# Output projection tile by tile with resident weights, and the expert stage by halves of 512 tokens

**Profiler page.** The page is one execution under the profiler, slowest core; times in us unless marked ns, Lnnn a source line. Parts: engine busy times, 40 slices in busy tenths (PEclk is TensorE's granted clock), DMA queues, the critical chain, the costliest instruction groups (busy, mean ns, idle before and its releaser), DMA issues.

```text
span 3045.0 us, 61050 instructions
## 1 busy us (share of the span) xinstructions
PE 2739.9 (90%) x18414; PEld 1993.9 (65%) x18414; DVE 1592.6 (52%) x3002; ACT 1106.6 (36%) x2141; POOL 1277.4 (42%) x962
## 2 busy tenths in 40 slices
PE   5999999988799999997978999999798899999978
PEld 5876655684777555576577755658658675565954
DVE  4466677151646677614174666751426467774242
ACT  2213555315211455522421145552242125555133
POOL 4233555415332355641523245564242325556224
PEclk9999999999999999998999999999899999999989
DMA  4243221246524222115643322212563332221267
GB/s 147 70 136 82 55 53 28 71 120 229 199 86 131 71 55 54 35 63 157 225 174 113 110 59 54 54 42 70 177 235 129 123 122 51 54 50 32 70 201 252
DMA packets 194117, 322.69 MB, mean 106 GB/s; under 512 B 19088, under 2 KB 103056, under 8 KB 193360
## 3 DMA queue, kind: packets, MB, share of 16 engines
q1 hardware_dynamic: 172560, 245.49, 27.1%
q0 software_dynamic: 21312, 74.20, 7.2%
HBM read 209.51 MB, written 110.10 MB: 105 GB/s over the span
## 4 chain that ended last, share of the span: by engine, by line
PE 73%; DVE 9%; issue 7%; DMA 5%; POOL 3%; ACT 2%; SPq 1%; DVEq 1%; POOLq 0%; ACTq 0%
PE ps L1249 11%; PE ps L1102 10%; PE ps L1121 10%; PE ps L1162 10%; PE ps L1181 9%; PE ps L1190 5%; PE ps L1286 4%; PE ps L1296 4%; PE ps L1086 3%; PE ps L1126 2%; PE ps L1055 2%; DVE work L897 1%; ACT work L698 1%; PE ps L1034 1%; POOL attn L506 1%
## 5 line engine op out<-in xcount | busy, mean ns | idle before, releaser
L911 DVE TENSOR_REDUCE mx<-ps 128x1 f32<-128x512 f32 (+3 forms) x1216 | 740.9, 653 | 411.4 <-PE ps L1126 270.5
L698 ACT ACTIVATE work<-ps 128x512 f32<-128x512 f32 (+3 forms) x1536 | 656.8, 496 | 601.8 <-PE ps L1162 512.0
L1162 PE MATMUL ps<-ring,kst 98*128 98x512 f32 (+3 forms) x1536 | 526.8, 385 | 24.3 <-ACT work L698 21.7
L1121 PE MATMUL ps<-kst,ring 96*128 96x512 f32 (+3 forms) x1536 | 499.1, 373 | 31.3 <-DMA kst<-qk_dram 21.1
L1102 PE MATMUL ps<-x_hi,ring 128*128 128x512 f32 x1280 | 410.3, 402 | 22.4 <-POOL attn L506 22.4
L1162 PEld LDWEIGHTS ps<-ring,kst 98*128 98x128 f32 x1536 | 276.5, 191 | 168.7 <-ACT work L698 97.3
L1249 PE MATMUL ps<-ring,x_hi 128*128 128x256 f32 x2048 | 374.4, 284 | 0.0
L465 POOL TENSOR_TENSOR ring<-raw,ring 128x1024 fp32r<-128x1024 f32 x80 | 190.0, 2383 | 436.5 <-ACT ring L625 436.4
L1121 PEld LDWEIGHTS ps<-kst,ring 96*128 96x128 f32 x1536 | 280.3, 193 | 133.1 <-issue 58.6
L523 POOL TENSOR_SCALAR_AFFINE_SELECT work<-work 128x512 f32<-128x512 f32 x256 | 162.0, 634 | 432.2 <-ACT work L698 432.2
L1181 PE MATMUL ps<-work,vg 128*32 128x512 f32 (+3 forms) x3072 | 305.6, 517 | 38.3 <-DVE attn L941 21.6
(11 more groups left out here) (108 smaller groups left out, 3487.8 us busy)
## 6 DMA issues: line engine op xcount, KB each, us to landing
raw<-chunks_dram SPq DMA_DIRECT2D x118, 512.0 KB, 3.8
ring<-qk_dram SPq DMA_DIRECT2D x192, 256.0 KB, 4.2
qk_dram<-r_hi SPq DMA_DIRECT2D x80, 256.0 KB, 2.1
qk_dram<-attn SPq DMA_DIRECT2D x80, 256.0 KB, 2.5
y_dram<-x_hi SPq DMA_DIRECT2D x32, 512.0 KB, 3.3
y_dram<-x_lo SPq DMA_DIRECT2D x32, 512.0 KB, 4.8
x_hi<-z_dram SPq DMA_DIRECT2D x16, 1024.0 KB, 9.2
out_dram<-h SPq DMA_DIRECT2D x32, 512.0 KB, 7.3
```

The source lines that it names most:

```text
L698: act.activation(work[:, n % 3, j, 0:w], ps[:, S_BANKS[(GQ * n + j) % 3], 0:w], ACT.Exp, scale=SCALE).then_inc(e_set, 1)
L911: v.tensor_reduce(out=mx[:, 1 - u, j:j + heads, qt, kh], in_=bank[:, 0:heads * w].rearrange("p (j n) -> p j n", j=heads), axis=AX_X, op=AL ...
L1121: last = mm_(bank[:, w * j:w * j + w], ring[0:96, 4 * (1 - u) + j0 + j, P * qt:P * qt + P], kst[0:96, 1 - u, H * kh:H * kh + w], start=Tru ...
L1162: mm_(ps[:, S_BANKS[(GQ * n + j) % 3], 0:w], kst[0:98, u, P * kt:P * kt + P], ring[0:98, 4 * u + j, q0:q0 + w], start=True, stop=True).the ...
```

**Old kernel.**

| what | value |
|---|---|
| time, median of 3 | 3045.74 us (3045.44 to 3047.36) |
| the profiled execution: its time, its span | 3046.75 us, 3045.0 us |
| TensorE matmuls busy | 2739.9 us (90%) |
| VectorE, ScalarE, GpSimd busy | 1592.6 (52%), 1106.6 (36%), 1277.4 us (42%) |
| granted TensorE clock, mean | 0.959 |
| granted clock 640 to 660, 680 to 690, 700 to 710 us | 1.00, 0.50, 1.00 |
| TensorE waits at the first expert matmul (L1286) for gathered rows | 61.6 us in total, longest 15.5 |
| transposes of one tile (L1034), at 653 us | 0.87 us |
| chain at the batch boundary: store of h, then gather of h | 7.80 us from 774.09, 8.38 us from 782.77 |

**Reference program.**

```python
h = weight[x] + 2 * sum(A[x * m] @ Bm for three (A, Bm, m))
a = attention(layernorm(h))          # per batch of 1024 tokens
h = h + a @ Wo.T                     # the output projection, 1024 x 1024
t = layernorm(h)[:, perm].reshape(tokens, 16, 64)
t = gelu(einsum('bhd,hdm->bhm', t, up))      # 64 -> 256 for each of 16 experts
t = einsum('bhm,hmd->bhd', t, down)          # 256 -> 64
h = h + t.reshape(tokens, 1024)[:, argsort(perm)]
```

**Patch.** The output projection keeps blocks 1 to 3 resident (block 2 in the places of the keys, of r_hi and of a_own) and, after block 0 for all tiles, does blocks 1, 2, 3 of one tile after the other. The second layer norm follows tile by tile. y_dram and z_dram are split in two by tokens: rows are stored, gathered, run through the experts, scattered and read back by halves of 512 tokens, and the last tile's transposes stand within the expert stage. d_out has four places of 512 tokens. The final transposes of tiles 0 to 2 stand within the last expert stages, with the adding and the storing of these tiles; 3 to 7 stay behind the embeddings.

```diff
...
+OUT = [(0, t) for t in range(T)] + [(n, t) for t in range(T - 2) for n in (1, 2, 3)]
+OUT += [(1, T - 2), (1, T - 1), (2, T - 2), (3, T - 2), (2, T - 1), (3, T - 1)]
+NOUT = len(OUT)
+NST = FH
+TURNS = [(2, t) for t in range(1, T - 1)] + [(3, T - 1)]
+W_SLOT = [0, 1, 2, 3, None, None, 0, 1, 2, 3, 0, 1]
+PAIRS = [pp for pp in range(FH // 2)] + [(pp + FH // 4) % (FH // 2) for pp in range(FH // 2)]
+F_BANKS = [6] * 4 + [0, 6] * 2
...
-        y_dram = nc.dram_tensor("y_dram", (2 * D, S), F32, kind="Internal").ap()
-        z_dram = nc.dram_tensor("z_dram", (D, S), F32, kind="Internal").ap()
+        y_dram = [nc.dram_tensor(f"y_dram{x}", (2 * D, H), F32, kind="Internal").ap() for x in range(2)]
+        z_dram = [nc.dram_tensor(f"z_dram{x}", (D, H), F32, kind="Internal").ap() for x in range(2)]
...
+        def wide(c):
+            if c == 20:
+                return kst[:, 0, :], kst[:, 1, :]
+            if c == 21:
+                return r_hi[:].rearrange("p u n -> p (u n)"), a_own[:]
+            return hi(W_SLOT[c - C_O]), lo(W_SLOT[c - C_O])
+        def gathered_in(hf, hh):
+            return (x_lo if hh < KT else x_hi)[:, hh % KT, H * hf:H * hf + H]
...
+                def z_cols(hf):
+                    for u in range(4):
+                        gate(z_out[u], b * 64 + 32 * hf + 32)
+                    for x in (2 * hf, 2 * hf + 1):
+                        cols = slice(2 * P * (x % 2), 2 * P * (x % 2) + 2 * P)
+                        sp.dma_start(z_sb[:, :, 2 * P * x:2 * P * x + 2 * P],
+                                     z_dram[hf][:, cols].rearrange("(k p) n -> p k n", p=P)).then_inc(z_in[x], 16)
+                def store_rows(t):
+                    gate(f_set, b * T + t + 3)
+                    sp.dma_start(out[bass.ds((b * T + t) * P, P), :], h[:, t, :]).then_inc(stored[t // 2], 16)
+                for t in range(4):
+                    y_rows(t)
...
-                for c in range(C_M):
+                for t in range(4, T):
+                    y_rows(t)
+                for c in range(2):
                     load_chunk(b + 1, c, c % 2)
-                gate(y_out, (b + 1) * (32 * T))
-                for u in range(2):
-                    gate(z_out[u], (b + 1) * (16 * FH // 4))
-                for x in range(4):
-                    cols = slice(2 * P * x, 2 * P * x + 2 * P)
-                    sp.dma_start(z_sb[:, :, cols], z_dram[:, cols].rearrange("(k p) n -> p k n", p=P)).then_inc(z_in[x], 16)
-                for t in range(T):
-                    gate(f_set, b * T + t + 3)
-                    sp.dma_start(out[bass.ds((b * T + t) * P, P), :], h[:, t, :]).then_inc(stored[t // 2], 16)
+                z_cols(0)
+                for c in range(2, 4):
+                    load_chunk(b + 1, c, c % 2)
+                for t in range(3):
+                    store_rows(t)
+                for c in range(4, C_M):
+                    load_chunk(b + 1, c, c % 2)
+                z_cols(1)
+                for t in range(3, T):
+                    store_rows(t)
...
+                def gather(hf, hh):
+                    pool.indirect_dma_start(f32(gathered_in(hf, hh)), None, y_dram[hf],
+                                            bass.IndirectOffsetOnAxis(ap=pu[:, hh:hh + 1], axis=0)).then_inc(t_in[8 * hf + PAIRS[8 * hf:].index(hh // 2)], 16)
...
-                for pp in range(FH // 2):
-                    for hh in (2 * pp, 2 * pp + 1):
-                        if hh + 4 < FH:
-                            gate(up_ps, (b * (FH // 2) + pp) * 4 + 3 + hh % 2)
-                            gather(hh + 4)
-                    if 2 <= pp < 6:
-                        lora_rows(pp - 2)
-                    for c in {3: (0,), 5: (1,), 6: (2,), 7: (3,)}.get(pp, ()):
+                for x in range(2):
+                    for hh in range(8 * x, 8 * x + 8):
+                        gather(0, hh)
+                    for c in (C_U + 2 * x, C_U + 2 * x + 1):
+                        wide_lo(c)
+                for st in range(NST):
+                    hf, pp = st // 8, PAIRS[st]
+                    if st == 3:
+                        gate(y_out[1], (b + 1) * 128)
+                    if 3 <= st < 7:
+                        for pp1 in PAIRS[8 + 2 * (st - 3):10 + 2 * (st - 3)]:
+                            for hh in (2 * pp1, 2 * pp1 + 1):
+                                gather(1, hh)
+                    if 8 <= st < 12:
+                        lora_rows(st - 8)
+                    for c in {11: (0,), 13: (1,), 14: (2,), 15: (3,)}.get(st, ()):
                         first_lo(b + 1, c)
-                    gate(dn_set, (b * (FH // 2) + pp + 1) * 2 + 4)
-                    pool.indirect_dma_start(z_dram, bass.IndirectOffsetOnAxis(ap=pd[:, pp:pp + 1], axis=0),
-                                            d_out[:, pp % 2, :], None).then_inc(z_out[pp % 2], 16)
+                    gate(dn_set, b * NST + st + 1 + 4)
+                    pool.indirect_dma_start(z_dram[hf], bass.IndirectOffsetOnAxis(ap=pd[:, pp:pp + 1], axis=0),
+                                            d_out[:, st % 4, :], None).then_inc(z_out[st % 4], 16)
...
+                for c in range(18, 22):
+                    wide_hi(c)
+                gate(op_ps, b * NOUT + T)
+                for c in range(22, C_U):
+                    wide_hi(c)
                 ln = b * 2 + 1
...
+                for t in range(T):
+                    if t == T - 2:
+                        gate(op_ps, b * NOUT + OUT.index((1, T - 1)) + 1)
+                        for c in range(C_U, C_U + 2):
+                            wide_hi(c)
+                    if t >= 1:
+                        stream_hi(ln, t - 1, 4 + 2 * ((t - 1) % 2))
+                    root(ln, t)
+                gate(op_ps, (b + 1) * NOUT)
+                for st in range(NST):
...
+                def layernorm_tile(ln, t):
+                    tile_stats(ln, t, 0)
+                    tile_stats(ln, t, 1)
+                    if t == T - 1:
+                        stream_lo(ln, t - 1, 4 + 2 * ((t - 1) % 2))
+                    tile_mean(ln, t)
+                    tile_var(ln, t)
+                    for step in range(4):
+                        newton(ln, t, step)
...
+                for i in range(T):
+                    add_output(i)
+                for i in range(T, NOUT):
+                    n, t = OUT[i]
+                    if n == 3 and 1 <= t < T - 1:
+                        stream_lo(b * 2 + 1, t - 1, 4 + 2 * ((t - 1) % 2))
+                    add_output(i)
+                    if n == 3:
+                        gate(op_set, b * NOUT + i + 1 + 8)
+                        layernorm_tile(b * 2 + 1, t)
+                for st in range(NST):
+                    downward_out(st)
+                    if st == 0:
+                        stream_lo(b * 2 + 1, T - 1, 4 + 2 * ((T - 1) % 2))
+                    if 12 <= st < 15:
+                        add_final(st - 12)
+                    if st >= 14:
+                        lora_lo(b + 1, st - 14)
+                for t in range(3, T):
+                    add_final(t)
...
+                for i, (n, t) in enumerate(OUT):
+                    if n == 0 and t == 4:
+                        pe.wait_ge(o_lo, (b + 1) * (2 * NKV) + 2)
+                    if t == 0:
+                        pe.wait_ge(w_lo, b * NCHUNK + C_O + n * 2 + 2 + 2)
+                    output(i)
+                    if (n, t) in TURNS:
+                        if t == 1:
+                            pe.wait_ge(op_set, b * NOUT + T + 8)
+                        turn_stream(b * 2 + 1, t - 1, 4 + 2 * ((t - 1) % 2), 2, y[:, (t - 1) % 2, :])
...
+                def up(st):
+                    hf, pp = st // 8, PAIRS[st]
+                    pe.wait_ge(t_in[st], (b + 1) * 32)
                     for e in range(2):
                         hh = 2 * pp + e
                         if hf == 0 and hh % 4 == 0:
                             pe.wait_ge(w_lo, b * NCHUNK + C_U + hh // 4 + 1 + 2)
...
-                for pp in range(FH // 2):
-                    up(pp, 0)
-                    if pp:
-                        downward(pp - 1, 1)
-                    up(pp, 1)
-                    downward(pp, 0)
+                def final(t):
+                    if t % 2 == 0:
+                        pe.wait_ge(z_in[t // 2], (b + 1) * 16)
+                    pe.wait_ge(f_set, b * T + t + (2 if t < 4 else 1))
+                    if t == 0:
+                        pe.wait_ge(y_lo, (b * 2 + 2) * T + 2)
+                    for k in range(KT):
+                        last = nc.tensor.transpose(ps[:, F_BANKS[t] + k // 4, P * (k % 4):P * (k % 4) + P], z_sb[:, k, P * t:P * t + P], ident[:])
+                    last.then_inc(f_ps, 1)
+                for st in range(NST):
+                    up(st)
+                    if st:
+                        downward(st - 1)
+                    if st == 1:
```

(166 more changed lines are left out.)

25 lines of the change are left out of this document (8 added, 17 removed).

**Forecast.** TensorE, 90% busy, was taken to bound the kernel, so only its idle stretches could be won. The terms, 100 + 30 + 4 - 8 = 126 us, were to give 2918 us, 8 times in 10 between 2885 and 2965 us.

**Effect.** New time over old: 0.9872, so faster.

The changed kernel took 3009.99 us (median of 4, 3001.59 to 3013.36) against 3046.55 us for the kernel before; the ratio is 0.9872, with a 95% interval of 0.9847 to 0.9896. It is 1.3% faster, less than the 2% from which a change is called faster here: some 37 us where 128 us had been forecast.

What follows compares the result with a forecast made beforehand.

Steps and rivals of the forecast that it cites:

- Layer norm, store and gather go beneath the output matmuls, 25 us a batch: Between last output tile and experts: 36.3 us shrink to 11 (four transposes, 7 us of waits); 100 us in four batches.
- The expert stage keeps its length, but for a wait of 2 us for the reload: In the expert stage, the first final tile waits in TensorE's order for a late reload: 2 us per batch, 8 lost.
- GpSimd as the danger: Expert stage: indirect issues rise from 32 to 56 a batch; if pacing it, 35 us lost per batch, 3060 us; called unlikely.
- The boundary gets 10 us shorter: Between batches, the next embedding follows the last final tile by 2 us instead of 12: 10 us, three times.
- 4 us at the end: After the last batch's experts, moving final tiles and first h stores into the expert stage saves 4 us once.

**Why the prediction was wrong.**

It forecast 2918 us, in a range of 2885 to 2965 us, and the kernel took 3010 us. The direction was right; of the 128 us forecast 37 came. **The main cause: the expert stage, which now starts 23 us a batch earlier, grew from 66 to 84 us, because ScalarE and GpSimd reach their parts of it too late in their own program order.** With eight low-rank gathers issued ahead of the stage, a copy of ScalarE moved behind two Gelus and the last tile's square root left out, the stage took 69 us and the kernel 2948 us, 62 us less than the changed kernel; as a square root is missing there, this is an account of the time and not a version to use. The terms of the forecast add up to 126 us, which would be 2920 us; the 2 us up to the 2918 us stated come from no term. Step by step:

- *Layer norm, store and gather go beneath the output matmuls, 25 us a batch.* The mechanism held, and from the first matmul of the output projection to the first expert matmul the trace shows 100.2 us instead of 123.1 to 123.6, so 23 us. That the number came so near is in part luck. The forecast took 36.3 us between the last output tile and the experts and left 11 of them, 7 of these for waits. In TensorE's timeline of the kernel before, the last output matmul ends at 667.18 us and the first expert matmul starts 26.1 us later:

```profile
666.90 0.28 PE L1249 MATMUL ps<-ring,x_hi 128*128 128x256 f32 x1
...
693.23 2.07 PE L1286 MATMUL ps<-x_lo,ring 128*128 128x512 f32 x4 [15.05 <-DMA x_lo<-y_dram,pu]
```

In the changed kernel 0.7 us are left of these, and the projection itself takes 99.5 us instead of 97.0. So what was there to win was taken 10 us too large and what would remain 8 us too large, and the two errors nearly cancel.
- *The expert stage keeps its length, but for a wait of 2 us for the reload.* This step failed, and it is the one that set the result: 83.0 to 84.5 us instead of 65.9 to 66.6, so 17.6 us a batch. The wait for the reload that the forecast did count hardly came: 0.6 us in one of the four stages. A hole is a time in which TensorE stands still. The 17.6 us are:
  - 8.2 us on average ahead of and in the last expert pair. GpSimd ran about 10 us late; the split of the next batch's first weight chunk came late, with it the load of the third chunk into the same buffer, and ScalarE's copy of that chunk stands ahead of a Gelu. TensorE stood still for 6.17 us and then took 3.78 us for matmuls that take 2.1 at full clock. With the eight low-rank gathers issued earlier, and nothing else changed, the stage took 75.0 to 76.8 us and the kernel 2974 us.
  - 3 us from a copy of the last tile that stands ahead of the Gelus of the second expert pair in ScalarE's order, and waits for a transposition that TensorE does after matmuls that come later. With the copy behind the Gelus this hole of 2.1 us was gone.
  - 3.6 us ahead of the matmuls of the second expert pair: the first Gelu stands behind the last tile's square root, which waits for VectorE's statistics. TensorE stood still for 3.71 us, the granted clock fell to 0.50, and the next eight matmuls took 3.78 us. With that square root left out, on top of the copy moved, the hole was 1.59 us and the clock 1.00.
  - the rest, 2.8 us, is what is left at 69 us against 66: three final transpositions and the last tile's at 0.9 us each (3.6 us) now stand in the stage, and of the holes 1.6 us are left; against that, the kernel before loses 2.7 us at the start of its stage: there 16 matmuls take 6.8 us with a granted clock of 0.50 from 690 to 695 us, and 4.1 us at full clock. The forecast counted the transpositions as moved and not as a cost, since they are done elsewhere before.
- *GpSimd as the danger: if its 56 issues paced the stage, each batch would lose 35 us and the time would be 3060 us.* The danger was there, the mechanism was too plain. GpSimd never paced the stage as a whole: 42 of the issues fall in the stage, 53 us at 1.25 us, as the gathers of the first half begin ahead of it. But from 696 to 738 us it went from one issue to the next, and so was late for one thing on which a chain of buffers and two program orders hung. The forecast looked at sum against sum, 70 us of issues beside 62 us of matmuls, and at scatters; it didn't follow what stands behind those issues in GpSimd's order.
- *The boundary gets 10 us shorter.* This step failed too, by half. It got 4.6 us shorter (96.8 to 97.6 us down to 92.3 to 93.0). The wait of GpSimd for stores of h all but vanished, from 50.0 us in total to 4.6 us, but it was not the only thing that held the next embedding. The final transposes end about 3 us earlier behind the experts, and the embedding follows 10.0 us behind them (11.7 us before), not the forecast 2: 5.19 us of TensorE without a releaser at the start of the loop's next pass (5.88 us before, hidden under the wait for h), then transposition, ScalarE with a table load, two steps of VectorE.
- *4 us at the end.* 6.4 us were measured.

The Trainium skill, PSUM — Partial Sum Buffer, Engine vs sequencer instructions, says that the queues of ScalarE, VectorE and GpSimd are strictly first in, first out. The traces agree for ScalarE: moving one copy behind two Gelus in its program took away a hole of 2.1 us in each batch, though no data dependence was changed.

The Trainium skill, Runtime: NRT & Kernel Launch, Instruction fetch mechanics, says that a taken branch to a place outside the fetched pages has to wait for a fetch. The 5.19 us of TensorE at the start of the pass fit that. In each of the 21 such pauses (three passes in each of seven kernels) the last 16 KB packet of the profile's instruction queue q8 was loaded within the pause, and TensorE went on 1.6 to 1.9 us after it had landed. So a wait for instructions is the likely cause; no run varied it, so it is not shown.

**What to carry to other kernels.**

When a stage is started earlier, go through each helper engine's program in order and ask for every instruction whether what it waits for is still early: work of the neighbouring stages (a weight copy, the last tile's norm) that stood in front of a stage's own work cost nothing while the stage started late. Compare not only the sum of a helper's work with the stage, but when it reaches the one instruction that something else hangs on; then put prefetches that need nothing of the stage where that engine idles, here 8 gathers a batch in 48 us of idle GpSimd, worth 29 us between the profiled executions and 36 us between the medians. And removing one wait at a loop boundary gives only the difference to the next one beneath it.

**What the runs showed of the hardware.**

- Two of the holes of TensorE cost more than their length, and two did not. After 3.71 us of idle time the granted clock was 0.50 from 676 to 680 us, the lower of its two levels (1.2 of 2.4 GHz), and eight matmuls took 3.78 us instead of 2.1; after the hole of 6.17 us again 0.50 from 746 to 750 us and 3.78 us. After a hole of 1.59 us, and after one of 2.12 us, the clock was 1.00 and they took 2.12 us.
- TensorE stood still without a releaser for 4.1 to 7.1 us at the start of each further pass of the loop over batches, in every kernel of this study: 16.2 us in total over three passes in the changed kernel, 16.7 us before. It went on 1.6 to 1.9 us after the last 16 KB packet of instructions had landed, each of the 21 times.
- ScalarE's table load ahead of the first Gelu took 1.28 us, and the Gelu began 1.29 us after the load's start. The Trainium skill, ScalarE: Activation LUTs, What ACT_TABLE_LOAD costs, gives 2.66 us for a switch, load and drain. From the end of the square root to the start of the Gelu the trace has 1.34 us, so of the drain it shows nothing, and here the measured time decides.
